# Linear attention in 32-row tiles, layernorms by a centring matrix, and another split of the softmax over heads, in a two-layer hybrid network

### Which function is being tuned?

```python
def _layernorm(x, axis=-1, eps=1e-05):
    m = jnp.mean(x, axis=axis, keepdims=True)
    v = jnp.var(x, axis=axis, keepdims=True)
    return (x - m) / jnp.sqrt(v + eps)
...
def _L1_attn_a_ref(x, Wq, bq, Wk, bk, Wv, bv, Wo, bo):   # 16 heads of 8
    scores = jnp.einsum('bqnd,bknd->bnqk', q, k) / jnp.sqrt(jnp.float32(D))
    attn = jax.nn.softmax(scores, axis=1)                # over the heads
    out = jnp.einsum('bnqk,bknd->bnqd', attn, v)
...
def _L1_attn_b_ref(x, ...):                              # 16 heads of 8
    gate_sig = jax.nn.sigmoid(_linear(x, gate_w, gate_b))
    gate_norm = gate_sig / (jnp.mean(gate_sig, axis=-1, keepdims=True) + EPS_GATE)
    q = jax.nn.elu(q * gate_norm) + 1.0                  # q, k, v: projections of
    k = jax.nn.elu(k * gate_norm) + 1.0                  # layernorm(x) * ln_g + ln_b
    kv_cum = jnp.cumsum(jnp.einsum('bhtd,bhtm->bhtdm', k, v), axis=2)
    out_num = jnp.einsum('bhtd,bhtdm->bhtm', q, kv_cum)
    out_den = jnp.einsum('bhtd,bhtd->bht', q, jnp.cumsum(k, axis=2))[..., None] + EPS_DEN
    return _linear(out_num / out_den, proj_w, proj_b)
```

### What was edited?

Layernorm: one product with the matrix (identity less 1/128) gives centred values, kept in PSUM. The variance product gives the variance on all partitions, ScalarE makes its inverse root by logarithm and exponential over 512 columns, and VectorE multiplies once.

Softmax over heads: GpSimd scales five planes and VectorE eleven. The second level of the sum over heads takes four pairs of planes in two operations, where it took three in one; TensorE adds four planes, not five, two at a time and the first two a fill later.

Gated projections: the inverse gate mean comes from ScalarE (logarithm, exponential), not from VectorE's reciprocal; the part below zero comes from ScalarE; GpSimd pads all values here.

Linear attention: a tile's scores are four products over 32 rows each, one to each row group of TensorE, against queries spread four ways (not sixteen), which ScalarE makes a chunk ahead. VectorE masks in two halves. Keys are turned four tiles at a time. The denominator is inverted by ScalarE, and numerators are scaled and projected inside the loop, which is unrolled. The staging copies of keys and values by GpSimd are gone.

```diff
 def layernorm(nc, norm, const, x, out):
...
-        std = s.sb("std", [P, NC, 4])
-        rstd = s.sb("rstd", [P, NC, 4])
-        diag = s.sb("diag", [P, NC, 4, P])
-        spread = s.ps("spread", [P, NC, CW])
+        rstd = s.sb("rstd", [P, T])
+        cen = s.ps("centred", [P, NC, CW])
         var = s.ps("var", [P, NC, CW])
...
+                def centre(c):
+                    nc.tensor.matmul(cen[:, c], const["centre"][:], x[:, chunk(c)],
+                                     start=True, stop=True).then_inc(norm.centred, 1)
+
+                def variance(c):
                     pe.wait_ge(norm.squared, b + c + 1)
...
+                nc.scalar.preload_act_table_set("natural_log_exp_and_others")
...
+                    nc.scalar.activation(sq[:, chunk(c)], cen[:, c], ACT.Square).then_inc(norm.squared, 1)
...
+                    nc.scalar.activation(log[:, chunk(c)], var[:, c], ACT.Ln, bias=const["eps"][:]).then_inc(norm.logged, 1)
+                    act.wait_ge(norm.logged, b + c + 1)
+                    nc.scalar.activation(rstd[:, chunk(c)], log[:, chunk(c)], ACT.Exp, scale=-0.5).then_inc(norm.rooted, 1)
...
+                square(1)
+                for c in range(NC):
+                    if c + 2 < NC:
+                        square(c + 2)
+                    root(c)
...
+                for c in range(NC):
+                    dve.wait_ge(norm.rooted, b + c + 1)
+                    nc.vector.tensor_tensor(out[:, chunk(c)], cen[:, c], rstd[:, chunk(c)],
                                             ALU.mult).then_inc(norm.out, 1)
...
+        ADDS = 4
+        POOL_HEADS = 5
         POOL_QUAD = 2
...
-                    e = ex[:, g % 2, 4 * POOL_QUAD:4 * POOL_QUAD + 4]
-                    nc.gpsimd.tensor_tensor(e, e, rtot[:, None, :].broadcast_to([P, 4, CW]),
+                    e = ex[:, g % 2, 4 * POOL_QUAD:4 * POOL_QUAD + POOL_HEADS]
+                    nc.gpsimd.tensor_tensor(e, e, rtot[:, None, :].broadcast_to([P, POOL_HEADS, CW]),
                                             ALU.mult).then_inc(pool_scaled, 1)
...
+                    if r >= POOL_QUAD:
                         pe.wait_ge(pool_scaled, g + 1)
-                    else:
+                    if r != POOL_QUAD:
                         pe.wait_ge(scaled, len(DVE_QUADS) * g + DVE_QUADS.index(r) + 1)
...
-                def sum_first(g):
-
-                    pe.wait_ge(added, ADDS * g + 2)
-                    if g:
+                def sum_half(g, half):
+                    pe.wait_ge(added, ADDS * g + 3 + half)
+                    if g and half == 0:
                         pe.wait_ge(copied, g)
                         pe.wait_ge(scaled, len(DVE_QUADS) * g)
-                    for i in (3, 7):
-                        nc.tensor.matmul(total[:], const["ident"][:], part[:, i], start=(i == 3), stop=False)
-
-                def sum_rest(g):
-                    pe.wait_ge(added, ADDS * g + 3)
-                    for i in range(3):
-                        last = nc.tensor.matmul(total[:], const["ident"][:], part[:, i], start=False, stop=(i == 2))
-                    last.then_inc(totalled, 1)
+                    for i in (2 * half, 2 * half + 1):
+                        last = nc.tensor.matmul(total[:], const["ident"][:], part[:, i], start=(i == 0), stop=(i == 3))
+                    if half:
+                        last.then_inc(totalled, 1)
                 for j in range(SL):
...
-                            sum_first(g + 1)
+                        if j == 2 and g + 1 < GROUPS:
+                            sum_half(g + 1, 0)
                     if g + 1 < GROUPS:
-                        sum_rest(g + 1)
...
-                    nc.vector.tensor_tensor(part[:, 0:3], part[:, 0:3], part[:, 4:7], ALU.add).then_inc(added, 1)
+                    for i in (0, 2):
+                        nc.vector.tensor_tensor(part[:, i:i + 2], part[:, i:i + 2], part[:, i + 4:i + 6],
+                                                ALU.add).then_inc(added, 1)
...
                 def scale_heads(g):
                     dve.wait_ge(inverted, g + 1)
                     for r in DVE_QUADS:
-                        e = ex[:, g % 2, 4 * r:4 * r + 4]
-                        nc.vector.tensor_tensor(e, e, total[:, None, :].broadcast_to([P, 4, CW]),
+                        first = 4 * POOL_QUAD + POOL_HEADS if r > POOL_QUAD else 4 * r
+                        e = ex[:, g % 2, first:4 * r + 4]
+                        nc.vector.tensor_tensor(e, e, total[:, None, :].broadcast_to([P, 4 * r + 4 - first, CW]),
                                                 ALU.mult).then_inc(scaled, 1)
...
+def gated_projections(nc, const, n, xn, w, vec, q, k, v_ext, v_pad):
...
+                nc.scalar.preload_act_table_set("natural_log_exp_and_others")
+                    nc.scalar.activation(log_mean[:, chunk(c)], ps[:, c], ACT.Ln, bias=const["eps"][:]).then_inc(logged, 1)
+                    act.wait_ge(logged, c + 1)
+                    nc.scalar.activation(rsum[:, chunk(c)], log_mean[:, chunk(c)], ACT.Exp, scale=-1.0).then_inc(inverted, 1)
                 for i, (m, c) in enumerate(items):
+                    act.wait_ge(lin_done, i + 1)
+                    if i >= 2:
+                        act.wait_ge(ex_done, i - 1)
+                    nc.scalar.activation(low[:, m], lin[:, m, chunk(c)], ACT.Relu, scale=-1.0).then_inc(low_done, 1)
                     act.wait_ge(low_done, i + 1)
-                    nc.scalar.activation(ex[:, m, chunk(c)], low[:, m, chunk(c)], ACT.Exp).then_inc(ex_done, 1)
+                    nc.scalar.activation(ex[:, m, chunk(c)], low[:, m], ACT.Exp, scale=-1.0).then_inc(ex_done, 1)
...
+                    for r in range(4):
+                        src = v_ext[:, 4 * g:4 * g + 4, 0:P].rearrange("p t (j r d) -> p t j r d", j=4, r=4)[:, :, :, r]
+                        nc.gpsimd.tensor_copy(v_pad[:, 4 * g:4 * g + 4, 4 * r:4 * r + 4, HD * r:HD * r + HD],
+                                              src).then_inc(v_padded, 1)
...
+def linear_attention(nc, const, x, q, k, v_ext, v_pad, w, vec):
...
+                def scores(t):
+                    if t % 4 == 0:
+                        pe.wait_ge(spread, t + 4)
+                    if t:
+                        pe.wait_ge(masked, 2 * t)
+                    for j in range(4):
+                        rows = slice(32 * j, 32 * j + 32)
+                        last = nc.tensor.matmul(qk[:, j], k[rows, tile(t)], q_spread[rows, t].rearrange("p r q -> p (r q)"),
+                                                start=True, stop=True, tile_position=(32 * j, 0))
+                    last.then_inc(qk_ps, 1)
+
...
+                def accumulate(t):
+                    if t % 4 == 0:
+                        pe.wait_ge(tok_in, t // 4 + 1)
+                    nc.tensor.matmul(st_ps[:, 0:2 * P], k_tok[:, t], v_ext[:, t], start=False, stop=False,
+                                     skip_group_check=True).then_inc(st_done, 1)
+
+                def project(c):
+                    pe.wait_ge(scaled, 4 * c + 4)
+                    pe.wait_ge(tok_in, min(c + 2, NC))
+                    if c:
+                        pe.wait_ge(added, c)
+                    nc.tensor.matmul(side[:], w["proj"], att[:, chunk(c)], start=True, stop=True).then_inc(projected, 1)
...
-                    nc.tensor.matmul(qk[:, c], w["proj"], att[:, chunk(c)], start=True, stop=True).then_inc(projected, 1)
+                turn(0)
+                scores(0)
+                for t in range(NT):
+                    if t + 1 < NT:
+                        scores(t + 1)
+                    attend(t)
+                    if t + 1 < NT:
+                        accumulate(t)
+                    if t % 4 == 0 and t:
+                        project(t // 4 - 1)
+                    if t % 4 == 1 and t // 4 + 1 < NC:
+                        turn(t // 4 + 1)
+                project(NC - 1)
...
+                def spread_queries(c, r):
+                    nc.scalar.activation(q_spread[:, 4 * c:4 * c + 4, r], q[:, chunk(c)].rearrange("p (t x) -> p t x", t=4),
+                                         ACT.Copy, scale=w["head_cols"][:, r:r + 1]).then_inc(spread, 1)
+
+                def by_token(c):
+                    act.wait_ge(turned, c + 1)
+                    nc.scalar.activation(k_tok[:, 4 * c:4 * c + 4].rearrange("p t d -> p (t d)"), side[:],
...
+                    if t:
+                        act.wait_ge(inverted, t)
+                    nc.scalar.activation(log_den[:], nd_ps[:, b, tile(1)], ACT.Ln, bias=const["eps"][:]).then_inc(logged, 1)
+                    act.wait_ge(logged, t + 1)
+                    if t >= 2:
+                        act.wait_ge(scaled, t - 1)
+                    nc.scalar.activation(rden[:, b], log_den[:], ACT.Exp, scale=-1.0).then_inc(inverted, 1)
...
+                def mask(t):
...
+                    for half in range(2):
```

(79 more changed lines are left out.)

228 lines of the change are left out of this document (76 added, 152 removed).

### What does the profiler show before the change?

How to read it: one execution, slowest core, us unless ns; L and a number is a source line. 1 busy time by engine, 2 the same in 40 slices (tenths; PEclk the granted TensorE clock), 3 DMA queues, 4 the chain that set the end, 5 groups by cost and what they waited for, 6 DMA issues and landing times. The chain is left out here.

```text
span 2799.2 us, 36055 instructions
## 1 busy us (share of the span) xinstructions
PE 2478.7 (89%) x13989; PEld 949.5 (34%) x13989; DVE 1985.2 (71%) x1660; ACT 1554.3 (56%) x1906; POOL 1003.4 (36%) x496
## 2 busy tenths in 40 slices
PE   5999899999989977485999999999999999987696
PEld 3444444444444433232222222222222222224353
DVE  4545645455454614734999999999999999977767
ACT  1333343333334333135988898889988999842111
POOL 0676676767668660000222222222222222211111
PEclk7999999999999989777999999999999999998798
DMA  2010100001010010004011111111011110100000
GB/s 73 20 25 13 35 16 21 19 18 25 20 28 16 17 47 36 0 5 81 12 16 16 15 25 16 16 16 25 14 15 16 15 14 15 16 17 0 1 0 16
DMA packets 214161, 56.59 MB, mean 20 GB/s; under 512 B 196976, under 2 KB 208368, under 8 KB 213360
## 3 DMA queue, kind: packets, MB, share of 16 engines
q1 hardware_dynamic: 213136, 54.21, 9.8%
q10 hardware_dynamic: 864, 0.20, 0.0%
HBM read 29.06 MB, written 4.19 MB: 12 GB/s over the span
## 5 line engine op out<-in xcount | busy, mean ns | idle before, releaser
L855 POOL TENSOR_TENSOR hs_exps<-hs_exps,hs_r_total 128x2048 f32<-128x2048 f32 x64 | 291.8, 4559 | 937.3 <-ACT hs_r_total L1012 937.3
L511 ACT ACTIVATE aa_probs<-aa_slot 128x1024 f32<-128x1024 f32 (+1 forms) x320 | 286.5, 895 | 545.6 <-PE aa_slot L442 313.4
L539 POOL TENSOR_TENSOR aa_den<-aa_den,aa_probs 128x1024 f32<-128x1024 f32 (+3 forms) x264 | 526.3, 1994 | 138.9 <-ACT aa_probs L511 113.6
L994 ACT ACTIVATE hs_rounded<-hs_slot 128x1024 bf16<-128x1024 f32 x512 | 492.6, 1054 | 49.1 <-PE hs_slot L912 49.1
L1002 ACT ACTIVATE hs_exps<-hs_slot 128x1024 f32<-128x1024 f32 x512 | 474.1, 1040 | 4.2 <-PE hs_slot L912 3.8
L1065 DVE TENSOR_TENSOR hs_exps<-hs_exps,hs_total 128x2048 f32<-128x2048 f32 x192 | 427.7, 2283 | 64.4 <-ACT hs_total L1009 64.4
L912 PE MATMUL hs_slot<-l1a_q_stack,l1a_k_tile 48*128 48x512 bf16 x2048 | 358.4, 388 | 25.2 <-PEq L688 18.4
L603 DVE TENSOR_REDUCE aa_part_max<-aa_slot 128x2 f32<-128x1024 f32 (+3 forms) x288 | 298.1, 1085 | 100.6 <-PE aa_slot L419 100.4
L904 PE MATMUL hs_slot<-hs_maxima,net_w_neg_ident_bf 128*128 128x512 bf16 x1024 | 296.9, 384 | 36.3 <-DVE hs_maxima L1048 36.3
L455 PE MATMUL aa_acc_y<-aa_probs,aa_values 128*64 128x512 f32 (+3 forms) x1280 | 303.9, 553 | 0.0
L1056 DVE TENSOR_TENSOR hs_part_sums<-hs_exps 128x2048 f32<-128x2048 f32 x128 | 287.2, 2284 | 7.6 <-ACT hs_exps L1002 7.6
(11 more groups left out here) (204 smaller groups left out, 2918.0 us busy)
## 6 DMA issues: line engine op xcount, KB each, us to landing
aa_across_swapped<-aa_across SPq DMA_DIRECT2D x128, 128.0 KB, 2.3
l1a_k_tile<-part_scratch SPq DMA_DIRECT2D x756, 16.0 KB
l_w_ff_tw<-in_ff_tw SPq DMA_DIRECT2D x2, 2048.0 KB, 9.9
l1a_v_padded<-l1a_v_by_token SPq DMA_DIRECT2D x256, 16.0 KB, 2.0
part_scratch<-ph_parts SPq DMA_DIRECT2D x8, 384.0 KB, 3.7
l1a_q_stack<-part_scratch SPq DMA_DIRECT2D x48, 64.0 KB
trig_w_trig<-in_trig SPq DMA_DIRECT2D x1, 2048.0 KB, 8.2
aa_weights<-in_aa_pairs SPq DMA_DIRECT2D x8, 192.0 KB, 2.5
```

The lines of the kernel that those rows point to most:

```text
L511: nc.scalar.activation(probs_of(step[2:])[:, :, a:], sl[:, :, a:], ACT.Exp, scale=1.0 / 8.0).then_inc(act_read, 1)
L539: nc.gpsimd.tensor_tensor(dst, dst, src, ALU.add).then_inc(added, 1)
L855: nc.gpsimd.tensor_tensor(e, e, rtot[:, None, :].broadcast_to([P, 4, CW]), ALU.mult).then_inc(pool_scaled, 1)
L994: nc.scalar.activation(rounded[:, g % 2, places(j)], slot[:, no % SLOTS], ACT.Copy).then_inc(read, 1)
```

### How long did it take before?

| what | us |
| --- | --- |
| median of three runs | 2813.86 |
| lowest, highest | 2795.91, 2817.29 |
| the profiled execution's own time | 2801.0 |
| its span | 2799.2 |
| TensorE busy | 2478.7 (89%) |
| VectorE busy | 1985.2 (71%) |
| ScalarE busy | 1554.3 (56%) |
| GpSimd busy | 1003.4 (36%) |
| the softmax over heads, from its first score product to its end | 1298.5 to about 2528 |
| the last of the layernorms ahead of the gated projections | 2562.7 to 2575.3 |
| the gated projections | 2575.6 to 2615.6 |
| linear attention with its output products | 2615.6 to 2761.4 |
| a bf16 score product of the softmax over heads, mean of 2048 | 0.388 |
| start of one masking to the next in linear attention | 2635.22, 2642.49 |

### Faster or slower?

| | before | after |
| --- | --- | --- |
| median | 2810.38 us | 2671.88 us |
| lowest, highest | 2795.91, 2817.29 | 2663.22, 2676.97 |
| the profiled execution's span | 2799.2 | 2661.1 |
| its granted TensorE clock | 0.949 | 0.955 |

A forecast was written before the change was run, and what follows sets the result against it. Each place had another limit: TensorE in linear attention, VectorE in gated projections, ScalarE in the new layernorms, VectorE's wait for the inverted total in softmax. Terms -57, -17, -27, -25 sum to -126 us: 2688 us, range 2650 to 2730.

The forecast's parts named there:

- four terms: Linear attention -57 us, gated projections -17, nine layernorms -27, softmax over heads -25; sum -126 us.
- Linear attention, predicted -57: Linear attention: overlapping row groups cut a tile from 7.3 to about 4.7 us, 42 us; reciprocals go, 13 us.
- The strongest way to be slower: Linear attention's 32-row products don't overlap, low clock; later maxima lengthen softmax groups: 2846 us; over 1% slower, chance 0.01.
- The other half of this way to be slower: Softmax over heads: later maxima lengthen every group by 1.5 us, +96 us.
- The softmax over heads, predicted -25: Softmax over heads: one plane less frees about 0.9 us of TensorE, maxima end later; 0.4 us a group, -25 us.
- The layernorms, predicted -27: Nine layernorms: 12.6 us each falls to about 10, ScalarE setting it, table load mostly hidden; -3 us each, -27 us.
- The gated projections, predicted -17: Gated projections, 40 us with VectorE busy 38: four reciprocals and the minima leave VectorE, -17 us.

### Why was the prediction right, term by term?

**The total.** The kernel went from 2810.4 to 2671.9 us, a ratio of 0.951 (0.946 to 0.956). The prediction said 2688 us, as the sum of four terms worth -126 us. In the two profiled executions those four stages give -136.3 us (-59.5, -13.6, -35.3, -27.9). Three terms came out short and one too large; the largest miss is the layernorms'. The main cause is linear attention, -59.5 us, and in it the score products that run in four row groups at once: with the same loop and products over all 128 rows, which took 3.60 us a tile in place of 1.14, the stage took 122.1 us in place of 86.3 and the kernel 2706.5 us, 34.6 us more.

**Linear attention, predicted -57, measured -59.5 us.** The prediction reasoned that bf16 products in two row groups already overlapped in the trace before, so that float32 products in four groups would too, a tile's scores falling from about 4 us to 1 and the tile from 7.3 to 4.7. Its evidence was read too generously: it set 0.60 us for four products over 48 rows against 0.39 us for one, but the recorded lengths of neighbours overlap in any case, and four products of the same width over all 128 rows took 1.04 us together in the same trace:

```profile
1389.20 1.04 PE L904 MATMUL hs_slot<-hs_maxima,net_w_neg_ident_bf 128*128 128x512 bf16 x4
```

The gain shown there was 1.7 times for two row groups, and the conclusion held. The scores went from 3.67 to 1.14 us at full clock, and the average step of the loop from 7.44 to 4.80 us. The other 23.7 us are what the new loop brings without the overlap. 13.3 of them lie behind the last masking, where four reciprocals of 3.34 us stood between the last output products (predicted: 13); 7.6 us lie inside the loop, where GpSimd's copies and VectorE's spreading went and the projections came in; 2.8 us lie ahead of the first masking. What each of these is worth by itself was not tried.

**The strongest way to be slower** was said to be 32-row products that don't overlap, at a low clock. It didn't happen, but it exists: with all four products in row group 0 (a kernel that leaves out the scores of twelve heads, with shapes and counts the same) the kernel took 2744.8 us and the stage 156.7 us, longer than the 145.8 us before the change. The scores took 3.69 us at full clock, and up to 6.52 us where it was low (granted 0.74 and 0.70 in two windows of 40 us). Even so that kernel was 2% faster than the one before (ratio 0.979, 0.972 to 0.986). The other half of this way to be slower, later maxima that lengthen every group of the softmax by 1.5 us, did not come: the groups became shorter.

**The softmax over heads, predicted -25, measured -27.9 us.** The prediction was 0.4 us for each of 64 groups, and the step from group to group fell from 18.45 to 17.97 us in the median. It named both parts, the plane less for TensorE and VectorE's even balance, but not that they depend on each other. There are two limits close together. One goes through TensorE, which adds the planes, and gave 18.45 us. Whether it is TensorE's own work (busy 194.3 of 200 us before the change) or the loop from ScalarE's exponentials through VectorE's additions and TensorE's totals back to ScalarE's inverse was not told apart: one plane less in the totals relieves both. The other limit is VectorE's own work. With the fifth plane on GpSimd alone the step stayed at 18.45 us, and VectorE turned 34 us less work into 30 us more waiting (stage 1214.2 us against 1213.0). With the new sum alone TensorE was busy 182.9 of 200 us, but VectorE, with 18.2 us of work a group, became the limit (1203.7 us). Only both together reach 1185.1 us: 9.3 us and about nothing apart, 27.9 us together.

**The layernorms, predicted -27, measured -35.3 us.** What was off is the size: 12.6 us less 3 us, nine times, was worked out from one layernorm that ran at full clock. At full clock it went from 12.7 to 10.0 us, 2.7 us and not 3; nine times 2.7 are 24. The rest is the clock. At the place behind channel attention, where the granted clock was 0.59 for the old layernorm and 0.76 for the new one, the old took 19.5 us and the new 12.9, because more of the old one's length is TensorE's (11 us busy against 7 at full clock, 18.3 against 10.0 there). Which layernorm meets the low clock differs between kernels, so part of the 35 us is chance: in the changed kernel and five variants of it the nine took 109.2 to 111.7 us, in the two kernels with the old ones 144.9 and 141.4. That puts the worth of this part at 30 to 36 us by the traces. With the old layernorms put back alone the kernel took 2700.5 us, 28.6 us more than the changed one, or about 35 by the ratios to the kernel before (0.964 against 0.951).

**The gated projections, predicted -17, measured -13.6 us.** The reciprocals, 3.35 us each, did leave VectorE. The term gave no account of what ends last then. It is two stretches, one behind the other. For the first 8.5 us of the stage VectorE can't go on, because ScalarE makes the first inverse only after a table load of 1.28 us, four sigmoids, a second such load, a logarithm and an exponential; with GpSimd's clearing moved out of the way, VectorE waited 6.61 us for it. Then VectorE's own work follows, 16.8 us almost without a break, and the stage was 25.7 us. With the clearing first, as in the changed kernel and five variants, it was 26.4 to 26.7 us, so the clearing costs at most about 1 us.

**What the prediction left out.** Causal attention was 4.8 us shorter in the profiled execution, with no change in its code; in the six kernels of the experiments it took 1012.0 to 1015.7 us against 1013.1 before, so this is not the change's. Channel attention became 1.7 us longer: ScalarE loads a table twice in it, 1.28 us each, where it did so once, since the layernorm ahead of it now leaves another set of functions loaded. With the old layernorms put back it took 67.7 us again, with one load.

### What carries over to other kernels?

If a product's contraction has only 32 useful rows, put four of them in the four row groups at once; read the gain from the duration of the whole set, and look at the granted clock, not at the busy share. When two limits on a step are within half a microsecond of each other, price the step by both: relieving one of them buys only the distance to the other, and two changes that each look worth little can pay together. A stage's price taken at one clock is not its price everywhere: read the stages that repeat at both levels, and give such a term a range, since which of them meets the low clock differed from kernel to kernel.

### What did the runs show of the hardware that was not expected?

- Products over 32 rows, one row group at a time, did not keep TensorE's clock: 0.74 and 0.70 granted in two windows of 40 us in which it was recorded busy 38.7 us each. Over 128 rows, or with four groups at once, the same loop had 1.00 once it was under way.
- Four float32 products of 32 rows in four row groups took 1.14 us, against 3.60 us for four over 128 rows and 3.69 us for four in one group, all at full clock. A product over fewer rows is no shorter by itself.
- A fill of 128x8192 float32 on GpSimd (6.93 us) with the next one (1.81 us) stretched a VectorE multiply-add of 128x512 in SBUF from 0.53 to 8.90 us. It ended 0.3 us after the fills did. The Trainium skill ("GPSIMD Engine Reference", Key points) says that GpSimd shares its SBUF interfaces with VectorE, with contention for instructions in a 2-port mode or with two SBUF inputs. The trace agrees in that the multiply-add ended only when the fills had; the mode isn't in it. A VectorE multiply that reads two tiles of SBUF was not stretched beside the same fill: 0.69 us, in the kernel that clears later.
